# Second attention: the whole query is copied out of PSUM, and GpSimd takes one of the three products of its rotation

## The chip, the cores and the metric

The kernel runs on one core of a Trainium2 chip. The metric is device time in microseconds (us) of one execution, and the median of several runs is compared. A core has five engines that run their own instruction streams and meet only through semaphores: TensorE (matrix products, PE in the profile; PEld is its loading of weights), VectorE (DVE), ScalarE (ACT), GpSimd (POOL) and SyncE (SP, which issues most DMAs). Matrix products land in PSUM, eight banks of 128 partitions by 512 float32 numbers; everything else lives in SBUF. GpSimd works here on SBUF alone.

## The reference, cut to what matters

The model is attention, a mixture of experts, a second attention, and the experts again. The change is in the second attention, with latent queries and keys and rotary positions (B = 4 sequences of S = 512 tokens, D = 512, 16 heads):

```python
q = ((x @ Wqa) @ Wqb).reshape(b, s, H, 128).transpose(0, 2, 1, 3)
q_nope, q_pe = q[..., :64], q[..., 64:]
even, odd = q_pe[..., 0::2], q_pe[..., 1::2]
r_even = even * cos - odd * sin        # the rotation
r_odd = odd * cos + even * sin
scores = concat(q_nope, rotated q_pe) @ concat(k_nope, rotated k_pe).T * 128 ** -0.5
probs = softmax(causal(scores))
x = x + concat_heads(probs @ v) @ Wo
```

The queries lie turned in the kernel, 128 numbers of a head in the partitions and 512 tokens in the columns. Partitions 0 to 63 hold `q_nope`; 64 to 95 hold the even, 96 to 127 the odd numbers of `q_pe`. So the rotation is one product of partitions 64 to 127 with the cosines into `ra`, two products of 32 partitions each with the sines, crosswise, into `rb`, and the sum of `ra` and `rb`.

## The kernel before, in words

Every product of float32 matrices is made of three matmuls (lines 74 to 76, `product`): each operand is held as a rounded part (`_hi`) and a remainder (`_lo`), and hi*hi, hi*lo and lo*hi are summed. ScalarE makes the `_hi` with a copy, VectorE or GpSimd the `_lo` with a subtraction.

The second attention works in 64 steps, s = 8p + 2b + odd: pair of heads p (8), sequence b (4), head of the pair (odd). The first and the last pair are written out, the six between are a loop on each engine (`over_pairs`). The steps are a software pipeline over three stages: step s projects the query of step s into bank 3, makes scores and probabilities of step u = s - 1, and the output of step v = s - 2. The order within a step is fixed by hand, and each engine waits on semaphores.

- TensorE (`mla_tensor`): the scores of u (banks 0 to 2), the projection of the query (nine matmuls into bank 3, semaphore `proj_done`), tiles 0 and 1 of the output of v (banks 6 and 7), ten transposes of the probabilities of u (line 840), in even steps the keys (`project_keys`, bank 4), with b = 0 also `combine` (bank 3, once the query is out of it), tiles 2 and 3 of the output of v (banks 6 and 7 again, each after the addition of tile 0 or 1, `y_added`), and the probabilities times the values (bank 5). The next step's scores wait for `q_lo` and `k_lo`.
- VectorE (`mla_vector`): reciprocal (line 1071), mask and maximum of u (line 1042), the rotation of s (`rotate`, lines 1231 to 1233, `rope_out`) once `proj_done` has come, the additions of tiles 0 and 1 to x (line 1050), the remainders of the probabilities (line 1056) and of the keys (line 1060), the additions of tiles 2 and 3, and the remainder of the values' product (line 1060).
- ScalarE (`mla_scalar`): four exponentials of u (line 968), each after its mask; the copy of partitions 0 to 63 of bank 3 to `qf` (line 986, `nope_out`); the rounding of the probabilities (line 974) and of the keys (line 998); the rounding of the whole query out of `qf` (line 1002) after `rope_added`; the rounding of the values' product (line 1018).
- GpSimd (`mla_gpsimd`): the addition `ra` + `rb` into partitions 64 to 127 of `qf` (line 1120, `rope_added`), the query's remainder (line 1130, `q_lo`), and between and behind them the remainders of the next pair's weights (line 958, semaphore `w_lo`), in the last step of a pair one of them stands ahead of line 1130.
- SyncE only loads the weights of a pair.

Between the latents and the first step the same `rotate` turns the shared keys (line 1335 adds on GpSimd, `rope_lo` is the last semaphore of it). In the last two steps of the last pair VectorE also measures the next normalisation (`mid`).

Of the kernel before, what the change touches and what calls it, by code (L numbers as in the profile page):

```python
# [25 lines left out]
ALU = mybir.AluOpType  # L26
# [3 lines left out]
P = 128  # L30
D = 512
KD = D // P
B = 4
# [4 lines left out]
HALF = 64  # L38
QUARTER = 32
KQ = 3  # L40
# [921 lines left out]
def mla_scalar(nc, act, m, a, free, mid=nothing, after=nothing):  # L962

    def exps(u, odd):
        for t in range(NT):
            act.wait_ge(a.masked, NT * u + t + 1)
            at = m.s[:, S_AT[t]:S_AT[t] + (t + 1) * P]
            nc.scalar.activation(at, at, ACT.Exp, bias=m.top[:, odd, t:t + 1], scale=-1.0,  # L968
                                 accum_out=m.rowsum[:, odd, t:t + 1]).then_inc(a.probs_ready, 1)

    def probs_hi(u):
        for g, (dst, n, src) in enumerate(((0, 512, 0), (512, 384, 1), (1024, 384, 2))):
            act.wait_ge(a.pt_done, 3 * u + g + 1)
            nc.scalar.activation(m.pt_hi[:, dst:dst + n], m.bank[src][:, 0:n], ACT.Copy).then_inc(a.pt_hi, 1)

    def step(p, b, odd, n1, new=True, mid=None):
        s = 8 * p + 2 * b + odd
        u = s - 1
        ahead = new and b == B - 1 and odd and not last_pair(p)
        if mid:  # L980
            mid()
        if n1:
            exps(u, 1 - odd)
        if new:
            act.wait_ge(a.proj_done, s + 1)
            nc.scalar.activation(m.qf[0:HALF, :], m.bank[3][0:HALF, :], ACT.Copy).then_inc(a.nope_out, 1)
            if ahead:
                split_pair(nc, act, m, a, p + 1, 0)
            if b == 0 and not odd and not first_pair(p):
                split_pair(nc, act, m, a, p, 2)  # L990
        if n1:
            probs_hi(u)
        if new:
            if odd:
                act.wait_ge(a.scores_done, NT * s)
            else:
                act.wait_ge(a.keys_done, 4 * p + b + 1)
            nc.scalar.activation(m.xT[HI][0:HALF, b, KQ, :], m.bank[4][HALF * odd:HALF * odd + HALF, :],
                                 ACT.Copy).then_inc(a.k_hi, 1)
            act.wait_ge(a.nope_out, s + 1)  # L1000
            act.wait_ge(a.rope_added, s + 1)
            nc.scalar.activation(m.q[HI][:, :], m.qf[:, :], ACT.Copy).then_inc(a.q_hi, 1)
            if b == 0:
                act.wait_ge(a.combined, 2 * p + odd + 1)
                if first_pair(p):
                    free(1)
                else:
                    act.wait_ge(a.y_done, 32 * p + 4 * odd - 4)
                nc.scalar.activation(m.wo[HI][:, one(odd), :], m.bank[3][:, :].rearrange("p (a n) -> p a n", a=1),
                                     ACT.Copy).then_inc(a.wo_hi, 1)  # L1010
                if not odd:
                    split_pair(nc, act, m, a, p, 3)
            if ahead:
                split_pair(nc, act, m, a, p + 1, 1)
        if n1:
            act.wait_ge(a.av_done, u + 1)
            ge(act, a.y_done, 4 * u)
            nc.scalar.activation(m.o[HI][:, :], m.bank[5][:, :], ACT.Copy).then_inc(a.o_hi, 1)
        if new and not odd:

            nc.scalar.activation(m.v[HI][:, :], m.ctok[:, b, :], ACT.Copy).then_inc(a.v_hi, 1)

    def steps(p):
        for b in range(B):
            for odd in range(2):
                step(p, b, odd, b + odd > 0 or not first_pair(p),
                     mid=(lambda: mid(odd)) if last_pair(p) and b == B - 1 else None)

    over_pairs(act, steps)
    after(0)  # L1030
    step(PAIRS, 0, 0, True, new=False)
    after(1)


def mla_vector(nc, dve, m, a, mid=nothing, late=nothing, after=nothing):
# [26 lines left out]
    def step(p, b, odd, n1, n2, new=True, mid=None):  # L1062
        s = 8 * p + 2 * b + odd
        u, v, bv = s - 1, s - 2, (b - 1) % B
        if mid:
            dve.wait_ge(a.y_added, NT * (s - 2))
            mid()
        if n1:
            dve.wait_ge(a.scores_done, NT * (u + 1))
        if n2:  # L1070
            nc.vector.reciprocal(m.inv[:, odd, :], m.rowsum[:, odd, :]).then_inc(a.inverted, 1)
        if n1:
            mask_and_max(u, 1 - odd)
        if new:
            dve.wait_ge(a.proj_done, s + 1)
            ge(dve, a.rope_added, s)
            rotate(nc, m, m.bank[3]).then_inc(a.rope_out, 1)
        if n2:
            dve.wait_ge(a.inverted, v + 1)
            add_output(v, bv, odd, (0, 1))  # L1080
        if n1:
            probs_lo(u)
        if new:
            dve.wait_ge(a.k_hi, s + 1)
            rest(m.xT[LO][0:HALF, b, KQ, :], m.bank[4][HALF * odd:HALF * odd + HALF, :], m.xT[HI][0:HALF, b, KQ, :], a.k_lo)
        if n2:
            add_output(v, bv, odd, (2, 3))
        if new and b == 0:
            dve.wait_ge(a.wo_hi, 2 * p + odd + 1)
            flat = m.bank[3][:, :].rearrange("p (a n) -> p a n", a=1)  # L1090
            rest(m.wo[LO][:, one(odd), :], flat, m.wo[HI][:, one(odd), :], a.wo_lo)
        if n1:
            dve.wait_ge(a.o_hi, u + 1)
            rest(m.o[LO][:, :], m.bank[5][:, :], m.o[HI][:, :], a.o_lo)
# [14 lines left out]
def mla_gpsimd(nc, pool, m, a):  # L1109

    def steps(p):
        for b in range(B):
            for odd in range(2):
                s = 8 * p + 2 * b + odd
                pool.wait_ge(a.rope_out, s + 1)
                ge(pool, a.q_lo, s)
                ge(pool, a.v_lo, 4 * p + b + odd)
                if b == 0:
                    pool.wait_ge(a.w_lo, 4 * p + (4 if odd else 2))
                nc.gpsimd.tensor_tensor(m.qf[HALF:P, :], m.ra[HALF:P, :], m.rb[HALF:P, :],  # L1120
                                        ALU.add).then_inc(a.rope_added, 1)
                ahead = b == B - 1 and odd and not last_pair(p)
                if ahead:
                    pool.wait_ge(a.rope_added, s + 1)
                    rest_pair(nc, pool, m, a, p + 1, 0)
                if b == 0 and not odd and not first_pair(p):
                    pool.wait_ge(a.rope_added, s + 1)
                    rest_pair(nc, pool, m, a, p, 2)
                pool.wait_ge(a.q_hi, s + 1)
                nc.gpsimd.tensor_tensor(m.q[LO][:, :], m.qf[:, :], m.q[HI][:, :].bitcast(F32),  # L1130
                                        ALU.subtract).then_inc(a.q_lo, 1)
                if b == 0 and not odd:
                    rest_pair(nc, pool, m, a, p, 3)
                if ahead:
                    rest_pair(nc, pool, m, a, p + 1, 1)
                if not odd:
                    pool.wait_ge(a.v_hi, 4 * p + b + 1)
                    nc.gpsimd.tensor_tensor(m.v[LO][:, :], m.ctok[:, b, :], m.v[HI][:, :].bitcast(F32),
                                            ALU.subtract).then_inc(a.v_lo, 1)

    over_pairs(pool, steps)
# [85 lines left out]

def rotate(nc, m, bank):

    e, o = HALF, HALF + QUARTER  # L1230
    nc.vector.tensor_tensor(m.ra[e:P, :], bank[e:P, :], m.rope[e:P, 0, :], ALU.mult)
    nc.vector.tensor_tensor(m.rb[e:o, :], bank[o:P, :], m.rope[o:P, 1, :], ALU.mult)
    return nc.vector.tensor_tensor(m.rb[o:P, :], bank[e:o, :], m.rope[e:o, 1, :], ALU.mult)  # L1233

# [941 lines left out]
class AttendSems:  # L2176
    def __init__(self, sem, mla):
# [26 lines left out]
        self.parts = 2  # L2204
        if mla:
            self.keys_done = sem("keys_done")
            self.combined = sem("combined")
            self.nope_out = sem("nope_out")
            self.rope_out = sem("rope_out")
            self.rope_added = sem("rope_added")  # L2210
        else:
            self.v_done = sem("v_done")
            self.vw_loaded = sem("vw_loaded")
            self.vw_hi = sem("vw_hi")
            self.vw_lo = sem("vw_lo")
# [75 lines left out]
def program(nc, x_in, wa, wva, woa, wb, wob, rope, gate, b1, wr, b1r, b2r, b2s, table, out):  # L2291
    with ExitStack() as ctx:
# [248 lines left out]
        def _(act):  # L2541
# [6 lines left out]
            def tiles(r):  # L2548
# [7 lines left out]
            latent_scalar(nc, act, m, lat, rt, woven(nothing, root(2), nothing, tile(2)),  # L2556
                          lambda: scale_scalar(nc, act, m, rt, g, 0, B - 1),
                          lambda: [split_pair(nc, act, m, a2, 0, part) for part in range(3)])
            mla_scalar(nc, act, m, a2, lambda i: act.wait_ge(lat.done, (KQ + 2) * B), root(3), tiles(3))
            ffn_scalar(nc, act, m, n, f, g, rt, a2, 1, xs_d[1])  # L2560

        @block.vector
# [151 lines left out]
```

## Time and profile before

| | |
|---|---|
| median of 3 runs | 2440.26 us (2439.38 to 2440.95) |
| profiled execution | 2442.46 us, its span 2440.7 us, mean granted clock 0.983 |
| busy over the span: TensorE / weight loads | 2306.0 us (94%) / 1979.7 us (81%) |
| VectorE | 1661.4 us (68%) |
| ScalarE | 1120.8 us (46%) |
| GpSimd | 611.0 us (25%) |
| second attention, first copy of a query to the last | 1452.3 to 2133.1 us of the span |

Times of an instruction are counted from the span's start. The shares of the whole span are averages over stages with different bounds; for this change only the stage of the second attention counts, so the prediction reads stretches of it, the waits in it and the timeline of single steps. Instructions of one engine overlap a little in the records, so a start is read against a start where it can be.

### The profile page before, as it was taken

To read this page: it belongs to the slowest core of one execution; us is meant where nothing else is said; L and a number is where in the kernel's file an instruction comes from. 1 tells how busy PE (TensorE), PEld (TensorE's weight loads), DVE (VectorE), ACT (ScalarE), POOL (GpSimd) and SP (SyncE) were. 2 spreads that over 40 slices of the span, in tenths; PEclk is the share of its full clock that TensorE was granted. 3 is DMA by queue.
4 is the path that set the end of the run, shared out by engine and by line. 5 is a ranking of instruction groups with operands and counts; after the bars stand their busy time and mean duration, and the time that the engine had idled before them with its cause. 6 is when DMAs were issued, how large, how long until landed. Compare 5 with 4: busy or idle time off the path is not lost. (4 is left out here: it accounts for less than half of the span.)

```text
span 2440.7 us, 40753 instructions
## 1 busy us (share of the span) xinstructions
PE 2306.0 (94%) x12966; PEld 1979.7 (81%) x12966; DVE 1661.4 (68%) x3852; ACT 1120.8 (46%) x2649; POOL 611.0 (25%) x497
## 2 busy tenths in 40 slices
PE   6999999999999999978999779999999999889997
PEld 5889898989898988856788558888888888767886
DVE  7555555564655554577666748998998999975666
ACT  3444444343434443443333435665666566542334
POOL 1111111110111111135121323333333333234223
PEclk9999999999999999989999889999999999999998
DMA  4524333334242424224885200000000000017866
GB/s 167 180 93 141 132 109 136 132 104 168 92 179 92 154 104 143 105 86 184 295 284 189 77 19 1 19 19 0 18 18 18 0 18 18 18 53 272 278 237 233
DMA packets 101006, 279.83 MB, mean 115 GB/s; under 512 B 8840, under 2 KB 11272, under 8 KB 95264
## 3 DMA queue, kind: packets, MB, share of 16 engines
q1 hardware_dynamic: 80032, 222.81, 25.9%
q0 software_dynamic: 11360, 37.76, 4.0%
q10 hardware_dynamic: 9504, 17.85, 2.2%
q8 instruction: 62, 1.02, 0.2%
q14 instruction: 48, 0.39, 0.1%
HBM read 133.40 MB, written 144.98 MB: 114 GB/s over the span
## 5 line engine op out<-in xcount | busy, mean ns | idle before, releaser
L74 PE MATMUL bank<-xT_hi,w_hi 128*128 128x512 f32 x864 | 349.7, 405 | 18.6 <-POOL w_lo L700 5.7
L76 PE MATMUL bank<-xT_hi,w_lo 128*128 128x512 f32 x864 | 343.3, 397 | 0.0
L75 PE MATMUL bank<-xT_lo,w_hi 128*128 128x512 f32 x864 | 343.3, 397 | 0.0
L619 DVE TENSOR_TENSOR hq_lo<-bank,hq_hi 128x512 fp32r<-128x512 f32 (+1 forms) x256 | 157.1, 624 | 251.5 <-ACT hq_hi L555 104.7
L609 DVE SCALAR_TENSOR_TENSOR x<-bank,inv,x 128x512 f32<-128x512 f32 x256 | 182.0, 748 | 170.6 <-PE bank L76 170.6
L74 PE MATMUL bank<-wo_hi,hq_hi 128*128 128x512 f32 x576 | 232.3, 403 | 15.3 <-DVE x L1050 13.7
L75 PE MATMUL bank<-wo_lo,hq_hi 128*128 128x512 f32 x576 | 226.7, 393 | 0.0
L76 PE MATMUL bank<-wo_hi,hq_lo 128*128 128x512 f32 x576 | 226.5, 393 | 0.0
L74 PEld LDWEIGHTS bank<-xT_hi,w_hi 128*128 128x128 f32 x864 | 166.2, 192 | 54.8 <-DVE xT_lo L178 9.8
L76 PEld LDWEIGHTS bank<-xT_hi,w_lo 128*128 128x128 f32 x864 | 165.5, 192 | 35.6
L75 PEld LDWEIGHTS bank<-xT_lo,w_hi 128*128 128x128 f32 x864 | 165.8, 192 | 33.9
L1199 POOL TENSOR_TENSOR arena<-raw,arena 128x1024 fp32r<-128x1024 f32 x24 | 57.9, 2413 | 527.5 <-ACT arena L1188 509.2
L968 ACT ACTIVATE s<-s,top 128x128 f32<-128x128 f32 (+3 forms) x256 | 140.9, 552 | 95.7 <-DVE top L1042 95.5
L1050 DVE SCALAR_TENSOR_TENSOR x<-bank,inv,x 128x512 f32<-128x512 f32 x256 | 179.9, 743 | 3.4 <-PE bank L76 0.4
L497 ACT ACTIVATE s<-s,top 128x128 f32<-128x128 f32 (+3 forms) x256 | 141.1, 553 | 75.0 <-DVE top L601 75.0
L1120 POOL TENSOR_TENSOR qf<-ra,rb 64x512 f32<-64x512 f32 x64 | 82.4, 1288 | 337.4 <-DVE rb L1233 334.5
L563 ACT ACTIVATE hq_hi<-bank 128x512 fp32r<-128x512 f32 x64 | 38.2, 597 | 256.7 <-PE bank L76 256.7
L74 PEld LDWEIGHTS bank<-wo_hi,hq_hi 128*128 128x128 f32 x576 | 108.6, 188 | 54.4 <-DVE x L1050 27.3
L76 PEld LDWEIGHTS bank<-wo_hi,hq_lo 128*128 128x128 f32 x576 | 108.5, 188 | 23.9
L76 PE MATMUL bank<-pt_hi,hq_lo 128*128 128x256 f32 (+2 forms) x384 | 124.7, 325 | 0.0
L75 PE MATMUL bank<-pt_lo,hq_hi 128*128 128x256 f32 (+2 forms) x384 | 124.4, 324 | 0.0
L74 PE MATMUL bank<-pt_hi,hq_hi 128*128 128x256 f32 (+2 forms) x384 | 124.3, 324 | 0.0
(297 smaller groups left out, 6309.4 us busy)
## 6 DMA issues: line engine op xcount, KB each, us to landing
sorted_x<-blank SPq DMA_DIRECT2D x48, 1584.0 KB, 10.9
arena<-split_w SPq DMA_DIRECT2D x32, 1024.0 KB, 5.9
split_w<-arena SPq DMA_DIRECT2D x48, 512.0 KB, 3.0
raw<-dram_wr SPq DMA_DIRECT2D x24, 512.0 KB, 5.9
w_raw<-dram_wa SPq DMA_DIRECT2D x16, 512.0 KB, 3.8
arrived<-routed_y SPq DMA_DIRECT2D x8, 1024.0 KB, 8.2
w_raw<-dram_wb SPq DMA_DIRECT2D x8, 768.0 KB, 4.4
row_pt_hi<-sorted_x ACTq DMA_DIRECT2D x22, 264.0 KB, 4.2
```

Source lines behind the costliest of these rows:

```text
L74: nc.tensor.matmul(out, hi, mov_hi, start=first, stop=False)
L75: nc.tensor.matmul(out, hi, mov_lo, start=False, stop=False)
L76: return nc.tensor.matmul(out, lo, mov_hi, start=False, stop=last)
L497: nc.scalar.activation(at, at, ACT.Exp, bias=m.top[:, b, t:t + 1], scale=-1.0, accum_out=m.rowsum[:, b, t:t + 1]).then_inc(a.probs_ready, 1)
L563: nc.scalar.activation(m.o[HI][:, :], m.bank[5][:, :], ACT.Copy).then_inc(a.o_hi, 1)
L609: nc.vector.scalar_tensor_tensor(out=xt, in0=m.bank[6 + t % 2][:, :], scalar=m.inv[:, b, t:t + 1], in1=xt, op0=ALU.mult, op1=ALU.add).then ...
L619: return nc.vector.tensor_tensor(out, bank, hi.bitcast(F32), ALU.subtract).then_inc(done, 1)
L968: nc.scalar.activation(at, at, ACT.Exp, bias=m.top[:, odd, t:t + 1], scale=-1.0, accum_out=m.rowsum[:, odd, t:t + 1]).then_inc(a.probs_rea ...
L1050: nc.vector.scalar_tensor_tensor(out=xt, in0=m.bank[6 + t % 2][:, :], scalar=m.inv[:, odd, t:t + 1], in1=xt, op0=ALU.mult, op1=ALU.add).th ...
L1120: nc.gpsimd.tensor_tensor(m.qf[HALF:P, :], m.ra[HALF:P, :], m.rb[HALF:P, :], ALU.add).then_inc(a.rope_added, 1)
L1199: nc.gpsimd.tensor_tensor(m.raw_lo, m.raw, m.prep_hi_t.bitcast(F32), ALU.subtract).then_inc(m.prep_lo, 2)
```

## The change

In the second attention, per step: ScalarE copies all 128 partitions of bank 3 to `qf` instead of 64. VectorE no longer multiplies with the cosines; it does the two sine products, after waiting for ScalarE's copy. GpSimd multiplies partitions 64 to 127 of `qf` with the cosines into `ra` as soon as the copy is done, and then adds `rb`, after waiting for that product and for the sine products. A semaphore `cosine_done` is new. Ahead of its very first copy ScalarE waits for the last `rope_lo`, since `qf` is used by the keys' rotation. The keys' rotation keeps its three products on VectorE.

```diff
@@ mla_scalar
             act.wait_ge(a.proj_done, s + 1)
-            nc.scalar.activation(m.qf[0:HALF, :], m.bank[3][0:HALF, :], ACT.Copy).then_inc(a.nope_out, 1)
+            if first_pair(p) and b == 0 and not odd:
+                free(2)
+            nc.scalar.activation(m.qf[:, :], m.bank[3][:, :], ACT.Copy).then_inc(a.nope_out, 1)
@@ mla_vector
             dve.wait_ge(a.proj_done, s + 1)
             ge(dve, a.rope_added, s)
-            rotate(nc, m, m.bank[3]).then_inc(a.rope_out, 1)
+            dve.wait_ge(a.nope_out, s + 1)
+            rotate_sine(nc, m, m.bank[3]).then_inc(a.rope_out, 1)
@@ mla_gpsimd
-                pool.wait_ge(a.rope_out, s + 1)
+                pool.wait_ge(a.nope_out, s + 1)
                 ge(pool, a.q_lo, s)
                 ge(pool, a.v_lo, 4 * p + b + odd)
                 if b == 0:
                     pool.wait_ge(a.w_lo, 4 * p + (4 if odd else 2))
+                nc.gpsimd.tensor_tensor(m.ra[HALF:P, :], m.qf[HALF:P, :], m.rope[HALF:P, 0, :],
+                                        ALU.mult).then_inc(a.cosine_done, 1)
+                pool.wait_ge(a.cosine_done, s + 1)
+                pool.wait_ge(a.rope_out, s + 1)
                 nc.gpsimd.tensor_tensor(m.qf[HALF:P, :], m.ra[HALF:P, :], m.rb[HALF:P, :],
                                         ALU.add).then_inc(a.rope_added, 1)
@@ rotate, still used for the keys
+    nc.vector.tensor_tensor(m.ra[HALF:P, :], bank[HALF:P, :], m.rope[HALF:P, 0, :], ALU.mult)
+    return rotate_sine(nc, m, bank)
+def rotate_sine(nc, m, bank):
     e, o = HALF, HALF + QUARTER
-    nc.vector.tensor_tensor(m.ra[e:P, :], bank[e:P, :], m.rope[e:P, 0, :], ALU.mult)
     nc.vector.tensor_tensor(m.rb[e:o, :], bank[o:P, :], m.rope[o:P, 1, :], ALU.mult)
     return nc.vector.tensor_tensor(m.rb[o:P, :], bank[e:o, :], m.rope[e:o, 1, :], ALU.mult)
@@ program
-            mla_scalar(nc, act, m, a2, lambda i: act.wait_ge(lat.done, (KQ + 2) * B), root(3), tiles(3))
+            mla_scalar(nc, act, m, a2, lambda i: act.wait_ge(lat.rope_lo, B) if i == 2 else act.wait_ge(lat.done, (KQ + 2) * B), root(3), tiles(3))
```

## Rows read from the trace of the kernel before

**Rows 1.** Stretches: one pair; busy us (instructions) per engine, clock, DMA, GB/s.

```profile
1708.00:1793.00 85.00, 83.42 (x459) 71.61 (x458) 76.86 (x171) 52.13 (x131) 31.17 (x24) 1.00 0.04 13
```

**Rows 2.** Waits from 1500 to 2110: waiter <- releaser, total us, times, longest.

```profile
DVE inv L1071 <- PE bank L76: 31.0, 50, 0.6
PEld bank L74 <- DVE x L1050: 23.7, 50, 0.8
...
PE bank L74 <- DVE x L1050: 11.6, 22, 0.5
```

**Rows 3.** Timeline, step 27: start, duration, engine, line, operation, tiles [idle before].

```profile
1740.47 0.71 ACT L968 ACTIVATE s<-s,top 128x512 f32<-128x512 f32 x1
1740.65 0.69 DVE L1231 TENSOR_TENSOR ra<-bank,raw 64x512 f32<-64x512 f32 x1 [0.27 <-PE bank L76]
...
1741.18 0.57 ACT L986 ACTIVATE qf<-bank 64x512 f32<-64x512 f32 x1
...
1741.81 1.25 PE L840 MATMUL bank<-ident,s 128*128 128x128 f32 x10
1742.06 0.69 DVE L1233 TENSOR_TENSOR rb<-bank,raw 32x512 f32<-32x512 f32 x1
...
1742.79 1.41 DVE L1050 SCALAR_TENSOR_TENSOR x<-bank,inv,x 128x512 f32<-128x512 f32 x2
1742.83 1.28 POOL L1120 TENSOR_TENSOR qf<-ra,rb 64x512 f32<-64x512 f32 x1 [3.71 <-DVE rb L1233]
...
1743.59 0.50 PE L74 MATMUL bank<-wo_hi,hq_hi 128*128 128x512 f32 x1 [0.53 <-DVE x L1050]
...
1744.33 0.62 ACT L1002 ACTIVATE hq_hi<-qf 128x512 fp32r<-128x512 f32 x1
...
1745.03 1.29 POOL L1130 TENSOR_TENSOR hq_lo<-qf,hq_hi 128x512 fp32r<-128x512 f32 x1 [0.92 <-ACT hq_hi L1002]
...
1747.01 0.28 PE L74 MATMUL bank<-xT_hi,hq_hi 128*128 128x256 f32 x1
```

**Rows 4.** Single lines: duration ns min/median/max, first and last start us, forms.

```profile
L1231 DVE TENSOR_TENSOR ra<-bank,raw x68: 694/694/696, 1388.9 to 2132.3; 64x512 f32<-64x512 f32 x68
...
L986 ACT ACTIVATE qf<-bank x64: 572/574/591, 1452.3 to 2133.1; 64x512 f32<-64x512 f32 x64
...
L1009 ACT ACTIVATE wo_hi<-bank x16: 578/598/602, 1456.6 to 2065.0; 128x512 fp32r<-128x512 f32 x16
...
L1050 DVE SCALAR_TENSOR_TENSOR x<-bank,inv,x x256: 729/743/753, 1476.6 to 2162.3; 128x512 f32<-128x512 f32 x128
...
L1120 POOL TENSOR_TENSOR qf<-ra,rb x64: 1268/1291/1306, 1454.6 to 2134.5; 64x512 f32<-64x512 f32 x64
```

**Rows 5.** Timeline, step 26 (even, b = 1): the weight load of tile 2.

```profile
1733.02 0.19 PEld L74 LDWEIGHTS bank<-wo_hi,hq_hi 128*128 128x128 f32 x1 [0.26 <-DVE x L1050]
```

**Rows 6.** Timelines, steps 24 and 25 (b = 0): additions, rotation, start of tile 2.

```profile
1710.48 1.41 DVE L1050 SCALAR_TENSOR_TENSOR x<-bank,inv,x 128x512 f32<-128x512 f32 x2
...
1712.00 0.40 PE L74 MATMUL bank<-wo_hi,hq_hi 128*128 128x512 f32 x1
...
1719.50 0.69 DVE L1231 TENSOR_TENSOR ra<-bank,raw 64x512 f32<-64x512 f32 x1 [0.27 <-PE bank L76]
...
1722.44 0.18 PEld L74 LDWEIGHTS bank<-wo_hi,hq_hi 128*128 128x128 f32 x1 [0.20 <-DVE x L1050]
1722.52 0.42 PE L74 MATMUL bank<-wo_hi,hq_hi 128*128 128x512 f32 x1
```

**Rows 7.** Timeline, step 23 (the last of a pair): remainder of the query, next scores.

```profile
1702.65 1.30 POOL L1130 TENSOR_TENSOR hq_lo<-qf,hq_hi 128x512 fp32r<-128x512 f32 x1
...
1704.14 0.28 PE L74 MATMUL bank<-xT_hi,hq_hi 128*128 128x256 f32 x1
```

**Rows 8.** Timeline of TensorE in steps 62 and 63: transposes, tile 2.

```profile
2118.27 2.39 PE L840 MATMUL bank<-ident,s 128*128 128x128 f32 x10 [3.79 <-ACT s L968]
...
2135.27 0.80 PE L74 MATMUL bank<-wo_hi,hq_hi 128*128 128x512 f32 x1 [0.71 <-DVE x L1050]
```

More of the change, by code:

```diff
@@ L2206, in __init__ @@
             self.keys_done = sem("keys_done")
+            self.cosine_done = sem("cosine_done")
             self.combined = sem("combined")
```

## The prediction

> **What bounds the kernel now.** I read the table of stretches first. In one pair of heads of the second attention (85 us, eight steps) TensorE is busy 83.42 of 85.00 us at a granted clock of 1.00, VectorE 76.86 us, ScalarE 52.13 us, GpSimd 31.17 us [rows 1]. So TensorE sets the pace, and the only thing that an edit on the other engines can give or take is the 1.58 us in which TensorE stands still. VectorE is full too, but not the bound: it idles 50 times ahead of the reciprocal that opens a step (31.0 us, 0.62 us each), waiting for the scores [rows 2].
>
> The waits say where TensorE's idle time is. From 1500 to 2110 us it waits for one thing only: line L1050 of VectorE, the addition of an output tile to x, 22 times and 11.6 us for the matmuls, 50 times and 23.7 us for the weight loads [rows 2]. The timeline of an odd step with b = 1 (step 27, where step 8p + 2b + odd is counted from 0) shows why [rows 3]. `output(v, (2, 3))` writes tile 2 into bank 6, and may do so only when VectorE has added tile 0 out of it. VectorE adds tile 0 right behind the rotation: first product at 1740.65, last one from 1742.06 to 1742.75, addition from 1742.79, and with its 743 ns [rows 4] it ends at 1743.53. TensorE restarts at 1743.59 after 0.53 us of idleness. The chain proj_done, rotation, addition of tile 0, tile 2 thus ends last in this step. In an even step with b > 0 the three matmuls of `project_keys` fill the gap, but the weight load of tile 2 still waits 0.26 us for the same addition [rows 5]: this kind of step has no slack either. In the odd step with b = 0 `combine` stands in the gap, the weight load waits 0.20 us and starts at 1722.44, 2.94 us after the rotation's start at 1719.50, the same distance as in step 27 (1743.59 less 1740.65); the matmul follows at 1722.52, so this step has 0.08 us of room [rows 3, 6]. Only in the even step with b = 0, with both of them in the gap, is there room: tile 2 starts at 1712.00, and the addition of tile 0 that began at 1710.48 has ended at 1711.22 [rows 6].
>
> **The change part by part.** *VectorE loses one product.* L1231 takes 694 ns, and the three products follow each other every 0.705 us (1740.65 to 1742.06 is two of them) [rows 3, 4]. That is 64 x 0.705 = 45 us of VectorE's busy time. Taken alone it would let the addition of tile 0 begin 0.70 us sooner.
>
> *VectorE gains a wait for ScalarE's copy.* The two sine products now wait for `nope_out` of the same step. ScalarE reaches its copy only behind the four exponentials: the last one starts at 1740.47 for 0.71 us, the copy starts at 1741.18, 0.53 us after the first product did, and takes 0.57 us [rows 3]. It ends at 1741.75. Behind this wait stand, on VectorE's in-order queue, the sine products, both additions of tiles 0 and 1, the remainders of the probabilities and of the keys; TensorE waits for the first of the additions. So the new order is: release at 1741.79 (0.04 us after the copy, the distance that the first product keeps from the projection now; the bounds are 0.03 and the 0.08 us that GpSimd needs between L1002 and L1130 [rows 3]), products 1741.79 and 1742.49, end 1743.18. Today's end is 1742.75. The rotation ends 0.43 us later although it has a product less, because the wait (1741.79 less 1740.65 = 1.14 us) costs more than the product (0.705 us).
>
> *The copy grows from 64 to 128 partitions.* 512 elements per partition either way: 574 ns for L986 at 64 partitions, 598 ns for L1009, a copy of a whole bank with 128 [rows 4]. I take 0.02 us, between nothing and 0.03. Then the addition of tile 0, and with it tile 2 on TensorE, comes **0.45 us** later: at the bounds 0.42 (0.03 release, no growth) and 0.51 (0.08 release, 0.03 growth).
>
> In the Trainium skill, PSUM — Partial Sum Buffer, section "PSUM bank collisions raise a hardware error", two engines may not touch the same bank in the same 32 partitions at once, two reads included. By that rule the wait can't be dropped here: today the copy reads partitions 0 to 63 while the products read 64 to 127, afterwards both read the upper half. If the reads were free to overlap, the products would start with the projection, the addition of tile 0 would come 0.70 us sooner, and the 0.53 us of the odd steps would go (some 12 us faster); with the rule it is a chain of copy and products, as summed here.
>
> *GpSimd gains a product, and its addition starts later.* No row shows this multiplication; the nearest is L1120, an addition of the same shape, 1291 ns (1268 to 1306) [rows 4]. It starts 0.08 us behind the copy (1741.85), ends at 1743.14, and the addition waits for it and for the sine products: start at about 1743.29 against 1742.83 now, end 1744.58. ScalarE's rounding of the query, now at 1744.33, follows at 1744.66, the remainder L1130 ends at 1746.65, and the scores of the next step, which need it, start at 1747.01 today and 0.45 us later afterwards [rows 3]. Slack 0.8 us: the whole GpSimd chain costs nothing. The tightest place is the last step of a pair, where L958 stands ahead of L1130: L1130 ends at 1703.95 against scores at 1704.14 [rows 7]. Both move by about the same 0.46 and 0.45 us, so 0.15 us or so are left; seven such steps. Below nothing it can't go, since nobody waits for the addition in a way that ends last. Its price is between 0 and, if the product took 0.3 us more than L1120, 7 x 0.15 = 1 us.
>
> *The extra wait of ScalarE ahead of its first copy* (for the last `rope_lo` of the latents) asks for something that TensorE already waits for before it projects; I take it at nothing. Nothing on SP's queue moves, and no DMA is touched.
>
> **The sum.** Steps 2 to 61 run in the regular pattern and have an `output`: 60 steps. Seven are even with b = 0: 0 us, the room of [rows 6] is 0.78 us (1712.00 less 1711.22) against 0.45. Seven are odd with b = 0: 0.45 less 0.08 = 0.37 us each, 2.6 us (`combine` itself waits for the rotation's end, 0.45 us later as well, and is over before tile 2's new start). 46 have b > 0: 46 x 0.45 = 20.7 us. In step 62 TensorE waits 3.79 us for the exponentials and everything of the rotation lies behind other work [rows 8]: 0. In step 63 the tile waits 0.71 us for the addition [rows 8]; there VectorE starts the rotation without waiting for the projection, so the shift is larger, some 0.65 us. Steps 0 and 1 have no such tile: 0. Together 20.7 + 2.6 + 0.65 = **24.0 us**. What else could absorb it? The next step's masks start from the scores, the exponentials from the masks, the copy from the exponentials, so the distances within a step stay as they are and the delay comes anew in each. VectorE's idle 0.62 us ahead of the reciprocal stays, as TensorE is shifted by as much as VectorE is.
>
> The profiled execution took 2442.46 us with a span of 2440.7 us; its span becomes 2464.7 us. The median of the runs is 2440.26 us, and the same sum gives **2464 us**. By the bounds: 46 x 0.42 + 7 x 0.34 + 0.3 = 22.0 us and 46 x 0.51 + 7 x 0.43 + 0.7 + 1 = 28.2 us.
>
> **The rivals.** *VectorE's relief decides (faster).* VectorE is busy over 90% of the stage [rows 1]; if it got the copy in time, the addition of tile 0 would come sooner by up to 0.70 us and TensorE's 0.53 us in 23 odd steps would go: 2440 - 12 = 2428 us. The point from which it decides is a copy that ends 0.70 us or less after the projection; it ends 1.10 us after the first product's start, behind an exponential that depends on the mask of the same engine, so 0.4 us are missing. Even a copy that started with the projection would end 0.6 us after it and give under 0.1 us per step, 5 us in all. 2%.
>
> *The delay is hidden (no change).* If tile 2 waited for something besides this addition, or if its wait moved from one place to another inside the step, the time would stay within 2440 to 2444 us. Against it: the waits name nobody else on TensorE [rows 2]. 4%.
>
> *GpSimd becomes late (slower still).* If both of its instructions ran half as long again beside VectorE (0.65 us each), L1130 would end at 1747.95, 0.5 us after the scores' new start, in most steps: 2464 + 23 = 2487 us, and more in the last step of a pair. Against it: L1120 runs beside VectorE's additions now and stays between 1268 and 1306 ns [rows 4]. 5%.
>
> *The clock.* TensorE idles nearly 1 us per odd step then. The clock is granted at its upper level (2.4 GHz) throughout the stage with 0.53 us of idleness [rows 1]; behind the 3.79 us wait the ten transposes take 2.39 us in place of 1.25 us, as at the lower level (1.2 GHz) [rows 3, 8]. If it fell in each of 46 steps for these ten alone, that would be 46 x 1.14 = 52 us more, 2516 us. 2%.
>
> **How the numbers follow.** The forecast has 87%. The range takes in its bounds (2462 to 2468) and is widened on both sides by what shifts of phase in the clock's few drops elsewhere can do (one stretch of lower clock more or less is 1 to 3 us): 2457 to 2471. It leaves out the four rivals, 13%, and a little of the forecast. 0.2% (4.9 us) is about what a measurement of this kernel can tell from no change: faster 2%, same 5% (the hidden delay and small remains of the others), slower 93%.
>
> **What would show it.** Right: eight regular steps take 6 x 0.45 + 0.37 = 3.1 us longer than today; TensorE's waits for L1050 grow from 22 to about twice as many and from 0.53 to near 0.97 us in odd steps; VectorE idles about 1.1 us ahead of its first sine product, released by ScalarE's copy; VectorE's busy time is 45 us less; GpSimd's addition starts 2.6 us after the projection, and the scores wait for nobody; the granted clock is unchanged. Wrong: scores that wait for L1130, a clock below 1.00 in the stage, or steps that take as long as now.

## The result and the profile after

The changed kernel takes 2470.23 us (median of 4 runs, 2469.5 to 2475.19) against 2439.82 us: ratio 1.0127 with an interval of 1.0114 to 1.0139, so 30.4 us or 1.3% slower. Run again beside the later experiments it was 2471.56 against 2442.65 us: 1.0123 (1.0108 to 1.0139). The forecast was 24 us slower, 2464 us (2457 to 2471).

First the page of the changed kernel: span, then busy time of each engine, its share and its instructions.

```profile
span 2473.4 us, 40818 instructions
...
PE 2313.4 (94%) x12966; PEld 1980.2 (80%) x12966; DVE 1614.2 (65%) x3788; ACT 1127.4 (46%) x2649; POOL 692.2 (28%) x561
```

VectorE has 64 instructions and 47 us less than before, GpSimd 64 instructions and 81 us more. The work has moved as the change says, and the kernel is slower. One pair of heads, now in 89 us, answers to [rows 1] (same columns):

```profile
1720.00:1809.00 89.00, 84.36 (x459) 71.73 (x458) 71.50 (x162) 53.12 (x132) 41.30 (x32) 1.00 0.03 13
```

TensorE makes as many matmuls as in the 85 us of [rows 1], at the same granted clock of 1.00; it idles 4.64 us instead of 1.58. The length of a pair can be read from the ten transposes of the same kind of step, eight steps apart. Before: 1741.81 in [rows 3], and this one; the difference is 85.20 us.

```profile
1827.01 1.25 PE L840 MATMUL bank<-ident,s 128*128 128x128 f32 x10
```

After, step 27 starts its transposes at 1754.75 (below) and step 35 at 1843.73: 88.98 us, 3.8 us per pair.

```profile
1843.73 1.25 PE L840 MATMUL bank<-ident,s 128*128 128x128 f32 x10
```

The waits from 1500 to 2135 us say who is late (as [rows 2]):

```profile
DVE rb L1244 <- ACT qf L988: 86.0, 57, 1.5
...
PEld bank L74 <- DVE x L1052: 46.1, 50, 1.3
...
PE bank L74 <- DVE x L1052: 30.2, 43, 1.1
DVE inv L1073 <- PE bank L76: 29.6, 50, 0.7
ACT hq_hi L1004 <- POOL qf L1127: 22.3, 57, 0.4
POOL qf L1127 <- DVE rb L1245: 17.7, 57, 0.3
...
PE bank L74 <- DVE rb L1245: 2.6, 7, 0.4
```

VectorE now waits 1.51 us for ScalarE's copy in every step. TensorE's idle time for the addition of tile 0 (L1052, L1050 before) went from 11.6 us, 22 times, to 30.2 us, 43 times. GpSimd's chain appears only as ScalarE's wait, and nobody on TensorE waits for it. The timeline of step 27 shows the chain itself, as [rows 3]:

```profile
1753.42 0.71 ACT L968 ACTIVATE s<-s,top 128x512 f32<-128x512 f32 x1
...
1754.12 0.57 ACT L988 ACTIVATE qf<-bank 128x512 f32<-128x512 f32 x1
...
1754.75 1.25 PE L840 MATMUL bank<-ident,s 128*128 128x128 f32 x10
1754.77 1.27 POOL L1123 TENSOR_TENSOR ra<-qf,raw 64x512 f32<-64x512 f32 x1 [2.71 <-ACT qf L988]
1754.83 0.69 DVE L1244 TENSOR_TENSOR rb<-bank,raw 32x512 f32<-32x512 f32 x1 [1.51 <-ACT qf L988]
...
1755.53 0.69 DVE L1245 TENSOR_TENSOR rb<-bank,raw 32x512 f32<-32x512 f32 x1
1756.26 1.41 DVE L1052 SCALAR_TENSOR_TENSOR x<-bank,inv,x 128x512 f32<-128x512 f32 x2
1756.37 1.27 POOL L1127 TENSOR_TENSOR qf<-ra,rb 64x512 f32<-64x512 f32 x1 [0.32 <-DVE rb L1245]
...
1757.06 0.50 PE L74 MATMUL bank<-wo_hi,hq_hi 128*128 128x512 f32 x1 [1.06 <-DVE x L1052]
```

The copy still begins right behind the last exponential and still takes 0.57 us, with twice the partitions. Counted from the start of the transposes, which stand at the same distance behind the projection in both kernels, the addition of tile 0 begins 1.51 us later (1756.26 less 1754.75) where it began 0.98 us later (1742.79 less 1741.81): 0.53 us. Tile 2 on TensorE comes 2.31 us after them against 1.78: 0.53 us too. The release is not as forecast: the first sine product starts 0.14 us after the copy's end (1754.69), where GpSimd, released by the same copy, starts after 0.08 us and the forecast had 0.04.

### The profile page after: what moved, and what is told of

Its sections match the earlier page's. It is cut to its first block and busy times, and to the rows that moved or that the text cites. A ratio compares the mean times of both kernels' runs of the same rounds, so it can differ in the third digit from the quotient of the medians.

```text
span 2473.4 us, 40818 instructions
## 1 busy us (share of the span) xinstructions
PE 2313.4 (94%) x12966; PEld 1980.2 (80%) x12966; DVE 1614.2 (65%) x3788; ACT 1127.4 (46%) x2649; POOL 692.2 (28%) x561
## 5 line engine op out<-in xcount | busy, mean ns | idle before, releaser
L1052 DVE SCALAR_TENSOR_TENSOR x<-bank,inv,x 128x512 f32<-128x512 f32 x256 | 180.1, 744 | 3.4 <-PE bank L76 0.4
L1123 POOL TENSOR_TENSOR ra<-qf,raw 64x512 f32<-64x512 f32 x64 | 81.4, 1272 | 273.4 <-ACT qf L988 272.1
```

The lines of the kernel that those rows point to most:

```text
L1052: nc.vector.scalar_tensor_tensor(out=xt, in0=m.bank[6 + t % 2][:, :], scalar=m.inv[:, odd, t:t + 1], in1=xt, op0=ALU.mult, op1=ALU.add).th ...
L1123: nc.gpsimd.tensor_tensor(m.ra[HALF:P, :], m.qf[HALF:P, :], m.rope[HALF:P, 0, :], ALU.mult).then_inc(a.cosine_done, 1)
```

## The experiments

Each run is compared with the kernel before on the same chip. That kernel took 2443.02 us beside runs 1 to 4, 2442.65 beside 5, 6, 8 and the repeat of the changed kernel, and 2443.71 beside 7 and 9.

**1. The wait alone.** The kernel before, its three products and its copy of 64 partitions, with one line more in `mla_vector`:

```diff
             ge(dve, a.rope_added, s)
+            dve.wait_ge(a.nope_out, s + 1)
             rotate(nc, m, m.bank[3]).then_inc(a.rope_out, 1)
```

> The kernel before with one line more: VectorE waits for ScalarE's copy (64 partitions as before) ahead of its three products; GpSimd unchanged. If the wait is what costs (my theory: copy, rotation, addition of tile 0, tile 2 on TensorE is one chain): the first product starts 1.27 us after the projection's end instead of 0.04, the rotation ends 1.23 us later, and 46 regular steps with b > 0 and 7 odd ones with b = 0 grow by 1.23 us, the 7 even ones with b = 0 by 0.47 us, some 2 us in the last steps: 2440 + 70 = 2510 us. If the added GpSimd product or the wider copy is what costs: 2440 us.

Measured: 2519.91 us, ratio 1.0324 (1.0309 to 1.0339), 77 us slower. The waits of TensorE and VectorE from 1500 to 2100 us:

```profile
PE bank L74 <- DVE x L1050: 55.0, 39, 1.8
...
PE bank L74 <- DVE rb L1234: 8.8, 12, 1.1
...
DVE ra L1232 <- ACT qf L986: 75.5, 50, 1.5
```

The wait is enough; neither GpSimd's product nor the wider copy is in this kernel. Regular steps take 11.83 us, 1.25 us more than before. The change has the same wait and one product less: 1.25 less 0.71 is the 0.54 us that it costs per step. The 7 us above the forecast come from the even steps with b = 0, where `combine` (waiting for the rotation's end, up to 1.1 us in the second row) costs 0.68 us and not 0.47, from the last steps, and from the clock, which is told at the end.

**2. GpSimd's product left out.** The changed kernel without it, and so with queries that are not rotated rightly:

```diff
-                nc.gpsimd.tensor_tensor(m.ra[HALF:P, :], m.qf[HALF:P, :], m.rope[HALF:P, 0, :],
-                                        ALU.mult).then_inc(a.cosine_done, 1)
-                pool.wait_ge(a.cosine_done, s + 1)
```

> The changed kernel without GpSimd's product with the cosines (left out: ra keeps old numbers, so the queries are not rotated rightly), everything else kept. Theory of the copy chain: GpSimd's work is hidden, tile 2 waits as before, 2470 us, within 3 us. If GpSimd's longer chain or its company costs VectorE or TensorE something: back towards 2440 us.

Measured: 2472.79 us, ratio 1.0121 (1.0107 to 1.0136). The change minus its 81 us of GpSimd work is as slow as the change: that work is hidden, and it doesn't slow down VectorE. TensorE's wait from 1500 to 2100 us is the same one (28.4 us, 40 times in the changed kernel over that stretch):

```profile
PE bank L74 <- DVE x L1052: 28.6, 40, 1.1
```

**3. The relief without the wait.** The changed kernel, copy back at 64 partitions, no wait of VectorE for it (it leaves out the copy of the upper half, which GpSimd multiplies):

```diff
-            nc.scalar.activation(m.qf[:, :], m.bank[3][:, :], ACT.Copy).then_inc(a.nope_out, 1)
+            nc.scalar.activation(m.qf[0:HALF, :], m.bank[3][0:HALF, :], ACT.Copy).then_inc(a.nope_out, 1)
...
-            dve.wait_ge(a.nope_out, s + 1)
             rotate_sine(nc, m, m.bank[3]).then_inc(a.rope_out, 1)
```

> The changed kernel with the copy back at 64 partitions and without VectorE's wait for it (left out: the upper half of the query is not copied, GpSimd multiplies what the last step left there). So VectorE has one product less and no wait, GpSimd has both its instructions. Theory of the copy chain: the rotation ends 1.45 us after the projection, TensorE no longer waits for the addition of tile 0, and only the last step of a pair, where the query's remainder comes at 6.6 us against scores at 6.4, loses something: 46 + 7 steps gain 7 us together, 2433 us. If GpSimd's load costs: 2440 us or more. If VectorE's load were the bound: below 2425 us.

Measured: 2436.21 us (2431.25 to 2441.04), ratio 0.9974 (0.9964 to 0.9985), 6.8 us faster than before, by the interval 4 to 9. From the transposes of step 2 to those of step 62 it takes 637.1 us where the kernel before takes 642.7, so 5.6 us of it lie in the regular steps. The 45 us less on VectorE are worth about 7 us here, with the order of GpSimd's work as it is. TensorE no longer waits for the addition of tile 0; between 1500 and 2100 us it waits for GpSimd only:

```profile
PE bank L74 <- POOL hq_lo L1136: 7.3, 18, 0.8
...
DVE inv L1073 <- PE bank L76: 48.0, 56, 1.7
```

The next link is the query's remainder, as the forecast of this run had it for the last step of a pair, though it shows in the other odd steps too, with under 0.2 us. It is the one place where GpSimd's second instruction matters, and in the changed kernel it is covered, because the scores themselves come 0.53 us later.

**4 and 5. The 0.1 us behind the copy.** The changed kernel with one wait in place of three, and with the three in another order:

```diff
-            dve.wait_ge(a.proj_done, s + 1)
-            ge(dve, a.rope_added, s)
             dve.wait_ge(a.nope_out, s + 1)
```

> The changed kernel, but VectorE waits ahead of the sine products for nope_out alone: the waits for proj_done and rope_added, which nope_out implies, are gone. In the changed kernel the first sine product starts 0.14 us after the copy's end, where the forecast had 0.04. If the two further waits of the same instruction are what makes up the 0.1 us: start 0.03 to 0.05 us after the copy, 53 steps x 0.1 = 5 us less, 2465 us. If the copy's release itself is slow (or the read of the bank behind ScalarE's): 2470 us.

```diff
+            dve.wait_ge(a.nope_out, s + 1)
             dve.wait_ge(a.proj_done, s + 1)
             ge(dve, a.rope_added, s)
-            dve.wait_ge(a.nope_out, s + 1)
```

> The changed kernel with the same three waits ahead of the sine products, but the one for nope_out written first, then proj_done and rope_added. With a single wait the product started 0.03 us after the copy's end, with three 0.14 us. If what counts is that two satisfied waits stand behind the one that comes last: the product starts 0.03 to 0.05 us after the copy and the kernel is 5 us faster than the changed one, as the one with a single wait. If the number of waits counts: no change against the changed kernel.

Measured: 2466.31 us, ratio 1.0097 (1.0083 to 1.0112), and 2465.82 us, ratio 1.0101 (1.0085 to 1.0116); the changed kernel beside the latter took 2471.56 us:

> The changed kernel once more, beside the next ones on the same chip. 28 to 32 us over the kernel before, and the regular steps take 11.12 us.

Copy and first product, with the single wait:

```profile
1758.86 0.57 ACT L988 ACTIVATE qf<-bank 128x512 f32<-128x512 f32 x1
1759.46 0.70 DVE L1242 TENSOR_TENSOR rb<-bank,raw 32x512 f32<-32x512 f32 x1 [1.41 <-ACT qf L988]
```

with three waits, the one for the copy first:

```profile
1758.97 0.58 ACT L988 ACTIVATE qf<-bank 128x512 f32<-128x512 f32 x1
1759.58 0.69 DVE L1244 TENSOR_TENSOR rb<-bank,raw 32x512 f32<-32x512 f32 x1 [1.41 <-ACT qf L988]
```

and in the changed kernel, run again:

```profile
1760.23 0.57 ACT L988 ACTIVATE qf<-bank 128x512 f32<-128x512 f32 x1
1760.94 0.70 DVE L1244 TENSOR_TENSOR rb<-bank,raw 32x512 f32<-32x512 f32 x1 [1.51 <-ACT qf L988]
```

0.03, 0.03 and 0.14 us after the copy's end. Over all 64 steps it is 0.12 to 0.14 us in the changed kernel and, but for one step each, 0.02 to 0.04 in the other two. Two waits more cost nothing if they are written behind the late one; 0.1 us is lost if the late one is written last of three. The late one in the middle was not tried. 0.1 us in 53 steps is 5.3 us, the two kernels are 5 to 6 us faster than the changed one, and 23 us slower than before, which is what the forecast's sum gives with its own release.

**6. Tile 2 in another bank, in the kernel before.** With b > 0 bank 3 is free once the query has been copied and rotated. This is the core of the edit, in `output`; `add_output` reads the same banks:

```diff
+def y_bank(t, moved):
+    return (6, 7, 3, 6)[t] if moved else 6 + t % 2
+def y_freed(t, moved):
+    return (0, 0, 0, 1)[t] if moved else (0, 0, 1, 2)[t]
...
-            ge(pe, a.y_added, NT * v + t - 1)
+            ge(pe, a.y_added, NT * v + y_freed(t, moved))
+            if t == 2 and moved:
+                pe.wait_ge(a.nope_out, v + 3)
+                pe.wait_ge(a.rope_out, v + 3)
```

> The kernel before, rotation untouched, but in steps with b > 0 (all but the very last) tile 2 of the output goes to bank 3, which the query has left when the rotation ends, and tile 3 to bank 6; the next projection waits until tile 2 is added. If TensorE's wait for the addition of tile 0 is what ties it to VectorE (my theory): tile 2 starts at once behind the transposes, 0.5 us sooner in odd steps with b > 0 and 0.1 us in even ones; in the last step of a pair the scores then wait for the query's remainder (6.23 us). 16 x 0.5 + 7 x 0.1 + 23 x 0.1 = 11 us faster than before, 0.45%. If that wait only stands where another would: no change.

Measured: 2437.83 us, ratio 0.9977 (0.9968 to 0.9986): 5 us faster, half of what was expected. The wait of TensorE's matmuls for the addition is gone, and a new one took half of its place (1500 to 2100 us): the first matmul of probabilities times values waits for the probabilities' remainders:

```profile
PE bank L74 <- DVE pt_lo L1075: 6.3, 21, 0.4
```

**7. The same in the changed kernel.** The edit of 6, its other half shown here: the next projection waits until tile 2 has left bank 3.

```diff
     def project_q(s, p, b, odd):
+        ge(pe, a.y_added, NT * (s - 2) - 1)
```

> The changed kernel with tile 2 of the output in bank 3 for b > 0, tile 3 in bank 6, as in the run on the kernel before. Tile 2 then waits for the rotation's end (2.68 us after the projection) instead of the addition of tile 0 (3.46 us). If the change costs 29 us because tile 2 waits behind copy, products and addition, most of it goes: but in the run on the kernel before the wait came back in half its size at the remainders of the probabilities (L1056 there), which stand behind the additions, and these are 0.54 us later here. So the regular odd steps should come to 10.46 + 0.54 = 11.0 us, even ones to 10.9: 5 us faster than the changed kernel, 2466 us. If only tile 2's bank mattered: steps of 10.5 us and 2449 us.

Measured: 2467.69 us, ratio 1.0101 (1.0086 to 1.0117), 24 us over the kernel before where the changed one is 29 over it. Most of the loss stays, since everything on VectorE behind the wait is late and not the addition alone; TensorE now waits for the rotation's end and for the remainders:

```profile
PE bank L74 <- DVE pt_lo L1077: 10.8, 40, 0.4
PE bank L74 <- DVE rb L1264: 10.0, 27, 0.4
```

**8. The query's remainder first.** On top of 6, in the last step of a pair:

```diff
-                if ahead:
-                    pool.wait_ge(a.rope_added, s + 1)
-                    rest_pair(nc, pool, m, a, p + 1, 0)
...
                 if ahead:
+                    rest_pair(nc, pool, m, a, p + 1, 0)
                     rest_pair(nc, pool, m, a, p + 1, 1)
```

> As the kernel with tile 2 in bank 3, and in the last step of a pair GpSimd makes the query's remainder (L1130) ahead of the next weights' (L958) instead of behind it. The query's remainder then comes at 5.7 us in these steps too: 7 x 0.4 = 3 us faster than without, 14 us faster than the kernel before.

Measured: 2437.30 us, ratio 0.9976 (0.9967 to 0.9986). Nothing beyond 6 that can be told from noise. The last step of a pair takes 10.44 us in place of 10.56, 0.1 us less where 0.4 was expected, as TensorE is held up by the remainders of the probabilities too.

**9. The remainders of the probabilities ahead of the addition of tile 1**, on top of 8:

```diff
-            add_output(v, bv, odd, (0, 1), y_moved(p, b, odd, new))
+            add_output(v, bv, odd, (0,) if y_moved(p, b, odd, new) else (0, 1), y_moved(p, b, odd, new))
         if n1:
             probs_lo(u)
+        if n2 and y_moved(p, b, odd, new):
+            add_output(v, bv, odd, (1,), True)
```

> The kernel before with tile 2 in bank 3 and the query's remainder first, and in the same steps VectorE makes the remainders of the probabilities ahead of the addition of tile 1 instead of behind it. In the run with tile 2 in bank 3 TensorE waited 0.3 us per odd step for these remainders (21 times, 6.3 us), the regular steps took 10.46 us. If that is the next link of the chain: the wait goes, odd steps come to 10.1 us, 23 x 0.36 = 8 us less, 2429 us where the kernel before takes 2442.65. If something else is behind it (the keys' remainder at 5.8 us, VectorE's own load): 10.3 to 10.46 us, 2434 to 2437 us.

Measured: 2428.64 us, ratio 0.9946 (0.9933 to 0.996): 15 us faster than the kernel before, 44 us from the changed one (15 and its 29). In 85 us of the stage TensorE is busy 84.73 (columns as in [rows 1]), and between 1500 and 2100 us the profile names no wait of its matmuls on another engine (its weight loads still wait 5.8 us for the query's remainder and 5.6 us for additions, 0.3 us at the longest):

```profile
1600.00:1685.00 85.00, 84.73 (x468) 73.31 (x467) 78.04 (x173) 52.31 (x130) 31.82 (x25) 1.00 0.04 13
```

VectorE does its full rotation here and is busier than in either kernel, 78.04 of 85.00 us. Its load was not the bound; the order of its work was.

## Why the prediction was right, and where it was off

**The chain.** Copy, sine products, addition of tile 0, tile 2 on TensorE was named as the path that ends last. The first run shows that the wait alone makes it late, the second that GpSimd's product doesn't, the third that without the wait the kernel gains 7 us, the sixth that TensorE was tied to the addition through bank 6. That the copy starts 0.53 us after the first product used to, because of the exponentials, is unchanged in the trace: it starts 0.63 us ahead of the transposes in both kernels (1741.18 and 1754.12).

**The term that was mis-sized: the release of VectorE by the copy.** The forecast took 0.04 us, with 0.08 as its upper bound; it was 0.14 us. It came from rows where the last wait to be satisfied is the only one or the first that is written; none of the rows that the forecast used has the late wait written last. The fourth and fifth run show that this is the whole of it. The step shift is 0.54 us and not 0.45: 46 x 0.09 = 4 us of the 6 us that were missing.

Two of the signs came out larger, in part for the same reason. VectorE's idle time ahead of its first sine product was forecast as 1.1 us and is 1.51: 1.14 us of wait, 0.10 of release, and 0.27 that it already stood still for the projection [rows 3], which the forecast left out there. GpSimd's addition starts 2.8 us after the projection and not 2.6.

**The copy's width.** Taken at 0.02 us, with bounds of 0 and 0.03: L988 has a median of 576 ns against 574 in [rows 4]. So it costs nothing; the 598 ns of L1009, with a rounded output, were the wrong neighbour, and the error is small.

```profile
L988 ACT ACTIVATE qf<-bank x64: 572/576/599, 1453.7 to 2163.9; 128x512 f32<-128x512 f32 x64
```

**The steps by kind.** The even steps with b = 0 cost nothing, as forecast. The odd ones with b = 0 were put at 0.37 us, on the argument that `combine` is over before tile 2's new start. It is not. In step 25, `combine` starts 0.37 us late behind the rotation's end and tile 2 follows it with no gap of its own:

```profile
1732.49 1.25 PE L840 MATMUL bank<-ident,s 128*128 128x128 f32 x10
1734.10 0.47 PE L74 MATMUL bank<-w_hi 128*128 128x512 f32 x1 [0.37 <-DVE rb L1245]
...
1734.88 0.41 PE L74 MATMUL bank<-wo_hi,hq_hi 128*128 128x512 f32 x1
```

These steps cost 0.54 us like the others, which is 7 x 0.17 = 1.2 us more in all. With that a pair costs 7 x 0.54 = 3.8 us, as measured, where 3.1 was forecast, and 53 steps cost 28.6 us.

**The last steps.** Forecast 0.65 us. From the transposes of step 62 to those of step 63 it was 14.97 us, from the first row of [rows 8] to the first of these two, and 16.16 us more to those of step 64:

```profile
2133.24 1.31 PE L840 MATMUL bank<-ident,s 128*128 128x128 f32 x10 [2.87 <-ACT s L968]
...
2149.40 1.31 PE L840 MATMUL bank<-ident,s 128*128 128x128 f32 x10 [1.59 <-ACT s L968]
```

After the change it is 16.03 and 17.16 us:

```profile
2147.97 2.40 PE L840 MATMUL bank<-ident,s 128*128 128x128 f32 x10 [3.79 <-ACT s L968]
...
2164.00 2.40 PE L840 MATMUL bank<-ident,s 128*128 128x128 f32 x10 [2.88 <-ACT s L968]
...
2166.80 0.80 PE L74 MATMUL bank<-wo_hi,hq_hi 128*128 128x512 f32 x1 [0.40 <-DVE x L1052]
...
2181.16 1.31 PE L840 MATMUL bank<-ident,s 128*128 128x128 f32 x10 [1.60 <-ACT s L968]
```

The transposes of step 63 run at the lower clock now, 2.40 us in place of 1.31. In the run of the changed kernel beside the experiments the two distances are 15.17 and 16.97 us: the clock's phase differs from run to run, as does the span (2468.0 against 2473.4 us). The term that the forecast had here, tile 2 behind the addition, is 0.77 us (2.80 us behind the transposes against 2.03) and was 0.65. 28.6 us in the regular steps and 1 to 2 us here make the 30 us.

**The range.** The loss of 30.4 us lies above what the bounds of the sum allowed, 28.2 us. It is inside the range because that had been widened for shifts of the clock's phase, but 5 of the 6 missing us come from the release and from the steps with b = 0. That the time still falls inside is in part luck.

**GpSimd.** Price forecast between 0 and 1 us: 0. Its product takes 1272 ns, less than the addition that stood in for it (1291 ns).

**The rivals.** VectorE's relief was put at 12 us; run 3 gives 7. The hidden delay and the late GpSimd did not come. The clock stayed at its upper level from the transposes of step 2 to those of step 61; that it can fall in this stage when TensorE idles longer is seen in run 1. In the Trainium skill, PSUM — Partial Sum Buffer, section "PSUM bank collisions raise a hardware error", two reads of one bank and the same 32 partitions must be kept apart. No run here let them meet: run 3 dropped the wait and with it the copy's upper half. So what an overlap would do wasn't tried; 7 us is what the wait-free form would be worth with GpSimd's work in this order.

## What to carry to other kernels

Taking an instruction from a busy engine pays only if the engine that bounds the kernel waits for that engine somewhere, and a wait that comes with it is paid for by everything queued behind. Find the one wait of the bounding engine, write down the chain in front of it, and place the new wait in that chain before counting any relief. Here another bank for one tile and another order of the remainders on VectorE and GpSimd gave 15 us, where taking 45 us of work off VectorE cost 30.

## What the runs showed of the hardware that was not expected

The order in which waits are written ahead of a VectorE instruction counts: with the late one last of three the instruction started 0.14 us after its release, with it first, or alone, 0.03 us. On GpSimd it is similar. Its addition in the changed kernel, with the late wait written second of two, starts 0.15 us after the sine product's end (1756.22 to 1756.37), where before, with the late wait written first, it started 0.08 us behind it. In run 2, where the product between the waits is gone and the late wait stands last of four or five, it is 0.17 us:

```profile
1755.64 0.69 DVE L1242 TENSOR_TENSOR rb<-bank,raw 32x512 f32<-32x512 f32 x1
...
1756.50 1.27 POOL L1124 TENSOR_TENSOR qf<-ra,rb 64x512 f32<-64x512 f32 x1 [4.33 <-DVE rb L1242]
```

No run changed the order of GpSimd's waits alone.

In the first experiment, where TensorE stood still 1.77 us in odd steps, the granted clock fell twice between the transposes of step 2 and those of step 61; this is one such place, from the first matmul after the wait:

```profile
1513.54 0.50 PE L74 MATMUL bank<-wo_hi,hq_hi 128*128 128x512 f32 x1 [1.77 <-DVE x L1050]
1513.88 0.40 PE L75 MATMUL bank<-wo_lo,hq_hi 128*128 128x512 f32 x1
...
1514.94 0.63 PE L76 MATMUL bank<-wo_hi,hq_lo 128*128 128x512 f32 x1
```

and the stretch around it has a granted clock of 0.93:

```profile
1507.00:1532.00 25.00, 22.16 (x114) 18.77 (x113) 19.02 (x42) 12.43 (x31) 6.19 (x6) 0.93 0.00 1
```

Those two steps took 13.38 and 13.36 us instead of 11.83, 1.5 us each. In the other odd steps with this idle time it did not fall, so what tells them apart stays open. With the 1.06 us of the changed kernel it did not happen there, in either of its two profiles.
